# Order of four TensorE tasks in the last slot of an image: transposes of normalised tokens ahead of those of attended rows

## The chip, the core and the metric

The kernel runs on one core of one Trainium2 chip (the chip has eight; the others are idle here). The metric is the device time of one execution in microseconds. The time of the kernel before is a median of 3 runs: 7873.46 us, from 7872.43 to 7874.43.

## What is computed

The input is 32 images of 32 x 32 tokens with 128 channels. The reference adds to x a two-pass window attention, and then, token by token, a layer of four experts whose two best are chosen by scores from a graph attention over 524288 random edges. Cut to what matters here:

```python
x = x + window_attention(ln(x))          # windows of 8x8, plain, then shifted by 4 with a mask
t = tokens(x)                            # 32768 tokens
n = ln(t)
h = (n @ W_gat)                          # graph features, 4 heads x 4 experts
e = leaky_relu(a_src[src] + a_dst[dst])  # one score for each edge and head
scores = layernorm(segment_softmax_sum(e, h[src], dst) + b_gat).mean(heads)
out = t + sum_over_top2(w[e] * (gelu(n @ W1[e] + b1[e]) @ W2[e] + b2[e]))
```

Attention goes over 8 heads of 16 channels, in 16 windows of 64 tokens for each image. Its second pass takes the output of the first, rolled by (-4, -4), and its result is rolled back.

## The kernel before

It is written by hand, engine by engine, with semaphores, in three blocks one after the other. `attention` (L256) computes the attention and sorts the edges by their target. `edges` (L1176) reads the sorted keys, gathers the source rows by indirect DMAs and computes the four experts for all tokens. `combine` (L1720) gathers the sums and adds the two best experts. The change lies in `attention` alone.

**Trips and slots.** Every engine runs the same loop: trips n, one for each image, and in each 8 slots j, one for each pair of windows. Two streams are under way: A is the first pass for image n, B the second pass for image n - 2 (`LAG`, L371). In a slot TensorE (the block from L774 on) runs first the attention proper, a pipeline over three slots: `scores` of this slot's window pair (L881), `turn`, which transposes the exponentials of two slots ago (L902), and `weigh`, the product with the values of three slots ago (L914). After these come the slot's tasks (L948).

VectorE takes the maximum of the scores (`less_maximum`, L1125) and subtracts it (L1127), and every second slot normalises an output (L1111, L1114); the rest of its time in a slot it fills with a planned number of operations of the sort (L1035, L1040). ScalarE computes Exp (L751), evicts the transposed exponentials into pT (L758), and evicts the output of each task. GpSimd computes a few small numbers for the normalisation, SyncE issues the DMAs.

**Tasks.** A task is one PSUM bank's worth of TensorE work that ScalarE then evicts. The tasks of each slot stand in the table `SLOT_TASKS`, and after those of the table come the slot's sort turns (at most two; `place_sort`, L184, hands them out): transposes of sort keys (L874) that ScalarE evicts with L710. The first row of the table is slot 0, the last is slot 7:

```python
        SLOT_TASKS = [["Av0", "Bv0"],
                      ["Ak1", "Bk1", "Aq1"],
                      ["Bq1", "Av1", "Bv1"],
                      ["FT0", "FT1", "Ao1", "Bo1"],
                      ["Ak0", "Aq0"],
                      ["CH0", "CZ0"],
                      ["Bk0", "Bq0", "CZ1"],
                      ["Ao0", "Bo0", "CT0", "CT1"]]
```

- `Ao0`, `Bo0` (`attended`): four transposes each of normalised attention rows in att (L828). ScalarE evicts A's into ywin, the input windows of the second pass, with twelve small copies (L659 to L661), and B's into attB with six (L649 to L652).
- `CT0`, `CT1` (`tiles`): four transposes each of normalised tokens (L852), evicted into tnT with one copy each (L681). CT0 and CT1 belong to image n - 4. From tnT come the graph features (`CH0`, L861, one trip later in slot 5), and SyncE stores it to HBM (L519).
- `Av0`, `Bv0` in the next slot: values of the two streams (L819), evicted into vx (L632, L633).
- `Bk0` in slot 6: K rows of stream B (L807), which eight DMAs move on into km (L467) for the scores of the next trip's slot 0.

**Two banks by turn.** All tasks share the two banks `misc[0]` and `misc[1]`. The tasks are numbered in the order of the table, and this number gives bank and turn (L401 to L406):

```python
                for t in tasks_of(n, j):
                    i = len(place)
                    place[t if t[0] == "S" else (t, n - LAG[t])] = (i % 2, i // 2 + 1)
```

TensorE waits before a task until ScalarE has emptied the task before last, which used the same bank, and then counts `s_full` up (L789 to L793, L948 to L950):

```python
            def take(n, task):
                b, k = where(n, task)
                if k > 1:
                    pe.wait_ge(s_free[b], k - 1)
                return misc[b]
```

ScalarE waits for `s_full` and counts `s_free` up with its last copy. Both engines go through the table in the same order, and each runs its instructions in the order in which they stand. Whether the scores of the next slot can start thus hangs on the tasks ahead of them.

Of the kernel before, what the change touches and what calls it, by code (L numbers as in the profile page):

```python
# [255 lines left out]
def attention(nc, x, w_qkv, b_qkv, w_o, b_o, w_gat, att_src, att_dst, edge_index, x2_out, tnT_out, node_rows, sorted_keys):  # L256
# [8 lines left out]
    with ExitStack() as ctx:  # L265
# [6 lines left out]
        def sem(name):  # L272
# [94 lines left out]
                      ["Ak0", "Aq0"],  # L367
                      ["CH0", "CZ0"],
                      ["Bk0", "Bq0", "CZ1"],
                      ["Ao0", "Bo0", "CT0", "CT1"]]  # L370
        LAG = {"Av0": 0, "Bv0": 2, "Ak1": 0, "Bk1": 2, "Aq1": 0, "Bq1": 2, "Av1": 0, "Bv1": 2,  # L371
               "FT0": -1, "FT1": -1, "Ao1": 1, "Bo1": 3, "Ak0": -1, "Aq0": -1, "CH0": 5,
               "Bk0": 1, "Bq0": 1, "CZ0": 3, "CZ1": 3, "Ao0": 0, "Bo0": 2, "CT0": 4, "CT1": 4, "A": 0, "B": 2}
# [1563 lines left out]
def window_attention_graph_experts(nc, x, w_qkv, b_qkv, w_o, b_o, w_gat, att_src, att_dst, b_gat,  # L1937
                                   gamma, beta, w1, b1, w2, b2, edge_index, out):
    def dram(name, shape, dt=F32):
        return nc.dram_tensor(name, shape, dt, kind="Internal").ap()  # L1940

    sorted_keys = dram("sorted_keys", (1 + SORTED, 1))
    x2_rows = dram("x2_rows", (IMAGES, TOKENS, P))
    tokens_t = dram("tokens_t", (IMAGES, P, TOKENS))
    node_rows = dram("node_rows", (IMAGES, TOKENS, NROW))
    state_rows = dram("state_rows", (SORTED + P, NROW))
    expert_out = dram("expert_out", (IMAGES, TOKENS // UNIT, UNIT, EXPERTS * P))

    attention(nc, x, w_qkv, b_qkv, w_o, b_o, w_gat, att_src, att_dst, edge_index, x2_rows, tokens_t, node_rows, sorted_keys)

    with nc.sbuf_tensor("end_index", [P, HI], I32) as endi:
        edges(nc, sorted_keys.bitcast(I32), node_rows.rearrange("i t d -> (i t) d"), edge_index, tokens_t,
              w1, b1, w2, b2, state_rows, expert_out, endi)
        combine(nc, state_rows, endi, expert_out, x2_rows, b_gat, gamma, beta, out)
# [23 lines left out]
```

## Time and profile before

| | us |
|---|---|
| median of 3 runs | 7873.46 |
| the profiled execution, its own time | 7884.25 |
| its span, first to last instruction | 7882.7 |
| busy in the span: PE | 3944.5 |
| PEld (weight loads) | 2512.1 |
| DVE | 4962.2 |
| ACT | 2084.2 |
| POOL | 4886.4 |

Busy times are sums over all three blocks, in which different engines are at their limits; what happens in the attention block is read from the stretch up to about 1980 us. The engines are TensorE (PE, its weight loads PEld), VectorE (DVE), ScalarE (ACT), GpSimd (POOL) and SyncE (SP). In a timeline a row begins with its start and its length in us; an idle time of the engine ahead of it stands at the row's end in brackets with what ended it. Matmul ends are modelled, so starts are the safer numbers. ACT's instructions overlap a little, so that one starts before the end of the one ahead.

### The profile page before, as it was taken

To read this page: it belongs to the slowest core of one execution; us is meant where nothing else is said; L and a number is where in the kernel's file an instruction comes from. 1 tells how busy PE (TensorE), PEld (TensorE's weight loads), DVE (VectorE), ACT (ScalarE), POOL (GpSimd) and SP (SyncE) were. 2 spreads that over 40 slices of the span, in tenths; PEclk is the share of its full clock that TensorE was granted. 3 is DMA by queue.
4 is the path that set the end of the run, shared out by engine and by line. 5 is a ranking of instruction groups with operands and counts; after the bars stand their busy time and mean duration, and the time that the engine had idled before them with its cause. 6 is when DMAs were issued, how large, how long until landed. Compare 5 with 4: busy or idle time off the path is not lost. (4 is left out here: it accounts for less than half of the span.)

```text
span 7882.7 us, 90264 instructions
## 1 busy us (share of the span) xinstructions
PE 3944.5 (50%) x32089; PEld 2512.1 (32%) x32216; DVE 4962.2 (63%) x6509; ACT 2084.2 (26%) x4059; POOL 4886.4 (62%) x5602
## 2 busy tenths in 40 slices
PE   5889999987343343334334334334333433433347
PEld 3666666665222122122222212212212222221123
DVE  9999999988455455455455445545545545544568
ACT  4777777775111111111111111111111111111100
POOL 4222222212777777777777777777777777777674
PEclk8999999998666666666666666666666666666578
DMA  1222222211111111111111111111111111111189
GB/s 51 56 60 59 54 60 61 63 51 57 46 44 33 33 39 38 33 37 39 33 33 44 33 33 44 33 33 39 38 33 38 38 33 33 44 33 33 33 251 276
DMA packets 503673, 417.68 MB, mean 53 GB/s; under 512 B 160547, under 2 KB 400339, under 8 KB 502867
## 3 DMA queue, kind: packets, MB, share of 16 engines
q1 hardware_dynamic: 355842, 356.89, 14.4%
q0 software_dynamic: 147552, 56.96, 6.3%
q8 instruction: 190, 3.11, 0.2%
q14 instruction: 89, 0.72, 0.0%
HBM read 203.44 MB, written 176.45 MB: 48 GB/s over the span
## 5 line engine op out<-in xcount | busy, mean ns | idle before, releaser
L1622 POOL DMA_INDIRECT edge_G<-node_rows,edge_src x4352 | 4141.1, 952 | 1326.3 <-issue 1326.3
L1677 PE MATMUL edge_hbank<-edge_xt,edge_w 128*128 128x512 f32 x1024 | 703.2, 841 | 2782.1 <-ACT edge_hid L1647 2768.0
L1426 DVE TENSOR_TENSOR edge_oh<-edge_wbank,edge_dlf 128x3072 bf16<-128x3072 f32 x512 | 1681.8, 3350 | 47.1 <-PE edge_cbank L1702 32.1
L1383 DVE COPY edge_O<-edge_O 128x24 f32<-128x24 f32 x64 | 11.6, 181 | 2373.5 <-DMA edge_G<-node_rows,edge_src 2373.5
L1677 PEld LDWEIGHTS edge_hbank<-edge_xt,edge_w 128*128 128x128 f32 x1024 | 248.0, 270 | 3201.6 <-ACT edge_hid L1647 3056.3
L1702 PE MATMUL edge_cbank<-edge_oh 128*128 128x256 bf16 x4096 | 815.3, 369 | 640.6 <-DVE edge_oh L1426 639.9
L1657 ACT ACTIVATE edge_w<-edge_w 128x272 f32<-128x272 f32 x64 | 27.5, 429 | 4074.1 <-DVE edge_w L1397 4074.1
L569 POOL TENSOR_TENSOR attn_nw<-attn_st 128x8 f32<-128x8 f32 x64 | 42.4, 662 | 1413.2 <-DVE attn_st L1024 1413.2
L1702 PEld LDWEIGHTS edge_cbank<-edge_oh 128*128 128x128 bf16 x4096 | 479.4, 126 | 952.7 <-DVE edge_oh L1426 812.8
L1035 DVE TENSOR_TENSOR attn_keys<-attn_keys 128x1024 f32<-128x1024 f32 (+1 forms) x340 | 477.2, 1403 | 8.7 <-DVE attn_keys L1040 0.5
L1040 DVE TENSOR_TENSOR attn_keys<-attn_keys 128x1024 f32<-128x1024 f32 (+1 forms) x340 | 476.0, 1400 | 0.1
L1691 PE MATMUL edge_ybank<-edge_w,edge_hid 128*128 128x128 f32 x4096 | 474.3, 277 | 0.0
L1691 PEld LDWEIGHTS edge_ybank<-edge_w,edge_hid 128*128 128x128 f32 x4096 | 462.1, 192 | 26.1 <-ACT edge_hid L1647 26.1
L1647 ACT ACTIVATE edge_hid<-edge_hbank,edge_b1c 128x512 f32<-128x512 f32 x512 | 345.2, 687 | 238.7 <-PE edge_hbank L1677 237.9
L1125 DVE TENSOR_REDUCE attn_mx<-attn_score 128x16 f32<-128x1024 f32 (+1 forms) x272 | 314.3, 1156 | 88.6 <-PE attn_score L892 51.1
L892 PE MATMUL attn_score<-attn_km,attn_qT 64*64 64x256 f32 x4096 | 292.5, 399 | 85.9 <-DVE attn_S L1127 78.1
L1127 DVE TENSOR_TENSOR attn_S<-attn_score,attn_mx 128x1024 f32<-128x1024 f32 (+1 forms) x272 | 316.0, 1162 | 9.3
L1819 PE MATMUL comb_total<-comb_ye,comb_ident 128*128 128x512 f32 x512 | 240.8, 634 | 159.9 <-DVE comb_ye L1913 81.4
L926 PE MATMUL attn_out<-attn_vx,attn_pT 128*64 128x34 f32 x8192 | 298.0, 228 | 13.8 <-DVE attn_att L1114 13.8
L758 ACT ACTIVATE attn_pT<-attn_turn 128x1024 f32<-128x1024 f32 (+1 forms) x272 | 268.1, 986 | 128.8 <-PE attn_turn L911 127.1
L911 PE MATMUL attn_turn<-attn_ident,attn_S 128*128 128x128 f32 x2048 | 292.7, 286 | 0.8 <-ACT attn_pT L758 0.8
L1836 POOL DMA_INDIRECT comb_srow<-state_rows,end_index x256 | 241.9, 945 | 78.1 <-issue 78.1
(281 smaller groups left out, 6378.9 us busy)
## 6 DMA issues: line engine op xcount, KB each, us to landing
edge_G<-node_rows,edge_src POOLq DMA_INDIRECT x4352, 2.3
expert_out<-edge_yo SPq DMA_DIRECT2D x64, 1024.0 KB, 4.3
comb_ye<-expert_out SPq DMA_DIRECT2D x32, 2048.0 KB, 13.7
state_rows<-edge_O SPq DMA_DIRECT2D x64, 816.0 KB
attn_km<-attn_kT SPq DMA_DIRECT2D x1024, 32.0 KB, 2.0
attn_xin<-in_x SPq DMA_DIRECT2D x32, 512.0 KB, 4.3
attn_xres<-in_x SPq DMA_DIRECT2D x32, 512.0 KB, 5.3
x_rows<-attn_x SPq DMA_DIRECT2D x32, 512.0 KB, 3.3
```

The source lines that it names most:

```text
L911: last = pe.transpose(turn_bank[:, st, g * P:(g + 1) * P], src, ident[:, :])
L926: last = pe.matmul(out_bank[e * WTOK:(e + 1) * WTOK, j % OUT_SLOTS, c:c + VW], pT[j % 2][:, st, g, e * WTOK:(e + 1) * WTOK], vx[st][:, 2 * ...
L1035: return dve.tensor_tensor(out, a, b, ALU.min)
L1040: return dve.tensor_tensor(out, a, b, ALU.max)
L1125: dve.tensor_reduce(top, scores, AX_X, ALU.max).then_inc(s_mx, 1)
L1127: dve.tensor_tensor(S[j % RING_S][:, :, lo:hi, :, :].rearrange("p a s h k -> p a (s h) k"), scores, top.unsqueeze(3).to_broadcast([P, 2, ( ...
L1426: dve.tensor_tensor(oh[:, r:r + WIDE, :, :].rearrange("p t k n -> p (t k) n"), iota.unsqueeze(1).to_broadcast([P, 3 * WIDE, P]), dlf[:, t: ...
L1622: pool.indirect_dma_start(G[b][:, t, :], None, node_rows, bass.IndirectOffsetOnAxis(ap=src[b][:, t:t + 1], axis=0)).then_inc(s_g[b][2 * t ...
L1647: act.activation(hid[:, k, :], hbank[k % 2][:, :], ACT.Gelu, bias=b1c[:, k:k + 1]).then_inc(s_ge, 1)
L1677: pe.matmul(hbank[k % 2][:, :], w1[:, k // HB, (k % HB) * P:(k % HB + 1) * P], xt[b][:, :], start=True, stop=True).then_inc(s_l1, 1)
L1691: last = pe.matmul(ybank[:, t, x * P:(x + 1) * P], hid[:, x * HB + h, t * P:(t + 1) * P], w2[:, x, h, :], start=False, stop=(x == EXPERTS ...
L1702: pe.matmul(cbank[:, 0:HI], oh[:, t % RING, 0, :], oh[:, t % RING, 1:3, :].rearrange("p k n -> p (k n)"), start=(t == 0), stop=(t == HC - ...
```

## The change

In the last row of the table the pair CT0, CT1 goes ahead of Ao0, Bo0. Nothing else is edited:

```diff
                       ["CH0", "CZ0"],
                       ["Bk0", "Bq0", "CZ1"],
-                      ["Ao0", "Bo0", "CT0", "CT1"]]
+                      ["CT0", "CT1", "Ao0", "Bo0"]]
```

From the table come the order on TensorE, that on ScalarE, and the banks; the sort plan counts tasks only by slot and stays as it was. VectorE, GpSimd and SyncE keep their order.

TensorE, a last slot without sort turns, from the product with the values (`weigh`) to the next slot's scores. Before:

```order
L926 MATMUL attn_out<-attn_vx0,attn_pT0 64x34 x8
L926 MATMUL attn_out<-attn_vx1,attn_pT0 64x34 x8
L828 MATMUL attn_misc0<-attn_ident,attn_att0 128x128 x4
L828 MATMUL attn_misc1<-attn_ident,attn_att0 128x128 x4
L852 MATMUL attn_misc0<-attn_ident,attn_normed 128x128 x4
L852 MATMUL attn_misc1<-attn_ident,attn_normed 128x128 x4
L892 MATMUL attn_score<-attn_km0,attn_qT00 64x256 x4
```

The same place with the change:

```order
L926 MATMUL attn_out<-attn_vx0,attn_pT0 64x34 x8
L926 MATMUL attn_out<-attn_vx1,attn_pT0 64x34 x8
L852 MATMUL attn_misc0<-attn_ident,attn_normed 128x128 x4
L852 MATMUL attn_misc1<-attn_ident,attn_normed 128x128 x4
L828 MATMUL attn_misc0<-attn_ident,attn_att0 128x128 x4
L828 MATMUL attn_misc1<-attn_ident,attn_att0 128x128 x4
L892 MATMUL attn_score<-attn_km0,attn_qT00 64x256 x4
```

The two pairs have changed places; each pair uses both banks, so the second pair waits for the evictions of the first.

ScalarE at the end of the same slot, from the last copies into attB to Exp (L751) and pT (L758) of the next slot. Before:

```order
L649 ACTIVATE attn_attB<-attn_misc1,attn_bfold 128x8x24
L651 ACTIVATE attn_attB<-attn_misc1,attn_bfold 128x8x4
L652 ACTIVATE attn_attB<-attn_misc1,attn_bfold 128x8x4
L681 ACTIVATE attn_tnT<-attn_misc0 128x512
L681 ACTIVATE attn_tnT<-attn_misc1 128x512
L751 ACTIVATE attn_S3<-attn_S3 128x1024
L758 ACTIVATE attn_pT0<-attn_turn 128x1024
```

With the change, at the slot's start, from Exp and pT to the first copies into ywin:

```order
L751 ACTIVATE attn_S2<-attn_S2 128x1024
L758 ACTIVATE attn_pT1<-attn_turn 128x1024
L681 ACTIVATE attn_tnT<-attn_misc0 128x512
L681 ACTIVATE attn_tnT<-attn_misc1 128x512
L659 ACTIVATE attn_ywin0<-attn_misc0 128x4x4x4
L660 ACTIVATE attn_ywin0<-attn_misc0 128x3x4x4
L661 ACTIVATE attn_ywin0<-attn_misc0 128x4x4
```

The two copies into tnT have moved from the end of the slot's evictions to their head; Exp of the next slot now follows the copies into attB.

TensorE, a last slot with two sort turns (L874). Before:

```order
L828 MATMUL attn_misc1<-attn_ident,attn_att0 128x128 x4
L828 MATMUL attn_misc0<-attn_ident,attn_att0 128x128 x4
L852 MATMUL attn_misc1<-attn_ident,attn_normed 128x128 x4
L852 MATMUL attn_misc0<-attn_ident,attn_normed 128x128 x4
L874 MATMUL attn_misc1<-attn_ident,attn_keys1 128x128 x4
L874 MATMUL attn_misc0<-attn_ident,attn_keys1 128x128 x4
L892 MATMUL attn_score<-attn_km0,attn_qT00 64x256 x4
```

With the change:

```order
L852 MATMUL attn_misc1<-attn_ident,attn_normed 128x128 x4
L852 MATMUL attn_misc0<-attn_ident,attn_normed 128x128 x4
L828 MATMUL attn_misc1<-attn_ident,attn_att0 128x128 x4
L828 MATMUL attn_misc0<-attn_ident,attn_att0 128x128 x4
L874 MATMUL attn_misc1<-attn_ident,attn_keys1 128x128 x4
L874 MATMUL attn_misc0<-attn_ident,attn_keys1 128x128 x4
L892 MATMUL attn_score<-attn_km0,attn_qT00 64x256 x4
```

The turns stand behind all four tasks in both; the bank of the last turn is now the one that Bo0 used, where it was CT1's.

## Rows read from the trace of the kernel before

**Rows 1.** The page's section 2: busy tenths in 40 slices of the span.

```profile
DVE  9999999988455455455455445545545545544568
POOL 4222222212777777777777777777777777777674
```

**Rows 2.** Busy us of each engine in a mid-stage stretch, granted clock, DMA share, GB/s.

```profile
core 0: us, PE busy (x) PEld busy (x) DVE busy (x) ACT busy (x) POOL busy (x), PEclk, DMA share, GB/s
1000.00:1200.00 200.00, 182.48 (x2468) 130.80 (x2477) 190.68 (x227) 158.22 (x363) 47.06 (x102) 1.00 0.23 60
```

**Rows 3.** Waits over the first stage: us in total, times, longest us.

```profile
PE attn_score L892 <- DVE attn_S L1127: 78.1, 61, 4.0
DVE attn_mx L1125 <- PE attn_score L892: 51.1, 30, 4.4
```

**Rows 4.** Timeline of PE, a last slot without sort turns.

```profile
984.49 1.09 PE L828 MATMUL attn_misc<-attn_ident,attn_att 128*128 128x128 f32 x8
986.53 0.66 PE L852 MATMUL attn_misc<-attn_ident,attn_normed 128*128 128x128 f32 x4 [0.94 <-ACT attn_ywin L661]
987.84 0.66 PE L852 MATMUL attn_misc<-attn_ident,attn_normed 128*128 128x128 f32 x4 [0.66 <-ACT attn_attB L652]
988.43 1.09 PE L892 MATMUL attn_score<-attn_km,attn_qT 64*64 64x256 f32 x16
...
992.39 0.81 PE L819 MATMUL attn_misc<-attn_wfold,attn_ywin 128*64 128x64 f32 x22
```

**Rows 5.** Timeline of ACT, the same slot and the start of the next.

```profile
985.19 0.22 ACT L659 ACTIVATE attn_ywin<-attn_misc 128x64 f32<-128x64 f32 x1 [0.62 <-PE attn_misc L828]
...
986.17 0.30 ACT L661 ACTIVATE attn_ywin<-attn_misc 128x16 f32<-128x16 f32 x1
...
987.36 0.43 ACT L652 ACTIVATE attn_attB<-attn_misc,attn_bfold 128x32 f32<-128x32 f32 x1
...
988.53 0.60 ACT L681 ACTIVATE attn_tnT<-attn_misc 128x512 f32<-128x512 f32 x1 [0.26 <-PE attn_misc L852]
989.03 1.05 ACT L751 ACTIVATE attn_S<-attn_S 128x1024 f32<-128x1024 f32 x1
990.58 1.02 ACT L758 ACTIVATE attn_pT<-attn_turn 128x1024 f32<-128x1024 f32 x1 [0.50 <-PE attn_turn L911]
992.61 0.60 ACT L632 ACTIVATE attn_vx<-attn_misc 64x512 f32<-64x512 f32 x1 [1.00 <-PE attn_misc L819]
```

**Rows 6.** Timeline of PE, a last slot with two sort turns.

```profile
1039.99 1.09 PE L828 MATMUL attn_misc<-attn_ident,attn_att 128*128 128x128 f32 x8
...
1044.69 0.66 PE L874 MATMUL attn_misc<-attn_ident,attn_keys 128*128 128x128 f32 x4 [0.20 <-ACT attn_tnT L681]
1045.28 1.09 PE L892 MATMUL attn_score<-attn_km,attn_qT 64*64 64x256 f32 x16
```

**Rows 7.** Timeline of ACT, two 512-column copies in a row in that slot.

```profile
1044.04 0.60 ACT L681 ACTIVATE attn_tnT<-attn_misc 128x512 f32<-128x512 f32 x1 [0.25 <-PE attn_misc L852]
1044.53 0.60 ACT L710 ACTIVATE attn_keys<-attn_misc 128x512 f32<-128x512 f32 x1
```

**Rows 8.** Timeline of DVE: row maxima that waited, in order of time.

```profile
474.48 1.22 DVE L1125 TENSOR_REDUCE attn_mx<-attn_score 128x16 f32<-128x1024 f32 x1 [2.32 <-PE attn_score L892]
...
932.07 1.22 DVE L1125 TENSOR_REDUCE attn_mx<-attn_score 128x16 f32<-128x1024 f32 x1 [0.73 <-PE attn_score L892]
...
975.34 1.23 DVE L1125 TENSOR_REDUCE attn_mx<-attn_score 128x16 f32<-128x1024 f32 x1 [0.62 <-PE attn_score L897]
...
1046.44 1.23 DVE L1125 TENSOR_REDUCE attn_mx<-attn_score 128x16 f32<-128x1024 f32 x1 [2.37 <-PE attn_score L892]
...
1440.41 1.23 DVE L1125 TENSOR_REDUCE attn_mx<-attn_score 128x16 f32<-128x1024 f32 x1 [1.90 <-PE attn_score L892]
...
1783.51 1.23 DVE L1125 TENSOR_REDUCE attn_mx<-attn_score 128x16 f32<-128x1024 f32 x1 [0.86 <-PE attn_score L892]
```

**Rows 9.** SP's eight K-row DMAs, the scores behind them, and DMA times from issue.

```profile
1430.00 5.93 SPq L467 DMA_DIRECT2D attn_km<-attn_kT  x8
...
1439.25 1.09 PE L892 MATMUL attn_score<-attn_km,attn_qT 64*64 64x256 f32 x16
...
DMA to landing us min/median/max: 1.9/2.0/3.8
```

## Prediction

> **What bounds the kernel now.** I read the 40 slices of the page first. VectorE (DVE) is at nine tenths for the first ten slices and at half afterwards, where GpSimd (POOL) takes over at seven [rows 1]. The change touches only the first of these two regimes, the attention stage: ten slices of 197 us. The stages are separate blocks and the second reads the keys that the first has sorted, so a microsecond that leaves the first stage leaves the total.
>
> Second, the busy times of a stretch in mid-stage: in 200 us VectorE works 190.7, TensorE (PE) 182.5, ScalarE (ACT) 158.2, at a granted clock of 1.00, which is the 2.4 GHz level [rows 2]. VectorE is nearest to its bound, but TensorE is close behind.
>
> Third, the table of waits over the stage: VectorE's row maximum (L1125) waits for the score matmuls (L892) 51.1 us in 30 waits [rows 3]. I went through them one by one: 25 stand at the start of an image, right behind the last slot of the image before, the slot that the change reorders. Two more are at the start of early images whose last slot lacks the four tasks, one (2.5 us) is inside an image, the rest is crumbs. In the same stage TensorE's scores wait 61 times for VectorE's subtraction [rows 3]. So the two engines take turns: VectorE is busy right through most images, and once an image TensorE makes it wait.
>
> Why there? Fourth view, the timeline of one such slot. TensorE runs the eight transposes of attended rows from 984.49, then idles 0.94 us until ScalarE has emptied the first bank into ywin, and 0.66 us until it has emptied the second into attB; only then do the two CT tasks run and the next scores start, at 988.43 [rows 4]. Both idle times end on an eviction in many small pieces: twelve for ywin, from 985.19 to 986.47, six for attB, until 987.79. An eviction of a CT bank is one instruction of 0.60 us [rows 5].
>
> **The change, part by part.** No instruction is added or removed; SyncE, GpSimd and VectorE have their old order. On TensorE and ScalarE the pair CT0, CT1 goes ahead of Ao0, Bo0. The misc banks go by turn, so CT0 and Ao0 now share one bank and CT1 and Bo0 the other, with the pair that is cheap to evict in front.
>
> *A last slot without sort turns.* From the start of the slot's first transposes, 984.49:
> - CT0 at 984.49, CT1 right behind. ScalarE starts on a bank 0.70 after its first transpose (984.49 to 985.19 [rows 4, 5]), so tnT's first half is copied from 985.19 to 985.79.
> - Ao0 may then run: a released bank is taken up 0.06 later (986.47 to 986.53 [rows 4, 5]), so at 985.85.
> - The second copy follows 0.49 behind the first (1044.04 to 1044.53 [rows 7]) and ends at 986.28; Bo0 starts at 986.34.
> - Scores start 0.59 after the last four transposes start (987.84 to 988.43 [rows 4]): at 986.93 instead of 988.43. TensorE gains **1.5 us**.
>
> The ends for this price: 1.6 above, for TensorE idles 0.94 + 0.66 there and cannot win more than that [rows 4]; 0 below, if the wait only moves on. I take 1.5, since each step has its own row.
>
> *What now comes late, and who is queued behind it.* Ao0 and Bo0 are evicted later: ywin from 986.55 for 1.28, attB until 1.32 after that, 989.15. Behind this eviction stand Exp of the last window pair on ScalarE, which starts at 988.9 where it started at 989.03 [rows 5], because the four evictions have the same total as before; and the use of the second bank by Bv0 on TensorE, which comes at 992.39 - 1.5 = 990.9 [rows 4], 1.7 us after the bank is free. Next on ScalarE pT idled 0.50 and vx 1.00 for TensorE [rows 5]; both now find their input earlier. The readers of ywin and attB come a trip later. I cost the delay at nothing. If that cover were gone, Bv0 would give part of the 1.5 back.
>
> Earlier scores also need the K rows of stream B, moved by DMA just before. The tightest case: eight DMAs issued from 1430.00 to 1435.93, each landing 2.0 us (median) after its issue [rows 9], the last issued about 0.6 before the end, so landed near 1437.4; it can be some tenths more. Scores of that image would start at 1439.25 - 1.5 = 1437.75, A's before B's. It just fits, and the others have a microsecond more. The transfer of tnT to HBM leaves SyncE nearly 3 us earlier, and nobody in this stage reads its copy there.
>
> *A last slot with sort turns.* Nine last slots have two turns of sort keys (L874) as fifth and sixth task. There the same steps give: Ao0 at 1041.35, ywin out at 1043.33, attB out at 1044.65, and the second turn, which needs attB's bank, at 1044.70. Before, it started at 1044.69 [rows 6]. The scores stay at 1045.28. All four evictions must be done before the last turn, in whatever order, so the gain is **zero**, and VectorE's wait there (2.37 us in this one [rows 8]) stays.
>
> Here a rule of the Trainium skill weighs. The page Perfetto Trace Analysis, section Optimizing Tensor Performance, asks that independent matmul groups rotate through PSUM banks so that one group's evacuation overlaps the next group's matmuls. By it, two banks and the same four evictions would leave the order without effect, and the sum would be zero in every slot: rival 1. The turn slots fit it; the others do not, since the bank that Bo0 takes at 986.34 is wanted again only at 990.9.
>
> *The sum.* VectorE gains the smaller of 1.5 us and its wait.
> - Seven image starts without turns where it waits 1.70 to 2.60 us (first and last: 2.32 and 1.90 [rows 8]): 7 x 1.5 = 10.5.
> - Seven where it waits 0.70 to 1.26 (first 0.73, last 0.86 [rows 8]; all seven 6.8): 6.8.
> - After two of the latter (0.73 each) TensorE does not wait for VectorE in that whole image. It keeps the 0.77 it has in hand, removing a wait of 0.62 in slot 6 [rows 8] and 0.1 at the next start: 2 x 0.75 = 1.5.
> - The starts of the last two images of stream B, waits of 0.21 and 0.72; the second is cut to 0.4 by its K rows: 0.6.
>
> Together **19.4 us**. In the remaining images (early ones above all) VectorE does not wait at the start and gains nothing. The profiled execution took 7884.25 us (span 7882.7), so it would become 7864.9. The runs shown have a median 10.8 below that execution, 7873.46, and so 7873.46 - 19.4 = **7854**. With 1.4 or 1.6 per slot the 9 starts that are limited by TensorE (seven, and the two with a remainder) move it by 0.9 either way.
>
> **Rivals.**
> 1. *The wait only moves*: each 1.5 us turns up again in front of Bv0, or TensorE stands on ScalarE all along. For it: ScalarE is busy 158 of 200 us [rows 2], and the slots with turns behave so. Against it: the 1.7 us left before Bv0. Time: 7873. The page of the Trainium skill named above would have it come out this way.
> 2. *Half of it is lost behind the start.* K rows land late, or VectorE, earlier by 1.5, meets scores of slot 1 or 2 that are no earlier. For it: the tight DMA case, and TensorE busy 91% of the stretch [rows 2]. Against it: TensorE is moved earlier by at least as much as VectorE. About 10 us: 7863.
> 3. *TensorE is the bound throughout.* Then each of 19 starts gives 1.5 us, also where VectorE shows little wait: 28, so 7845. Against it: TensorE waits 61 times for VectorE [rows 3].
> 4. *Slower: two hand-overs in place of one.* Now each attended bank waits for a copy and then for its own transposes, with ScalarE idle in between, and Exp and the sort turns stand behind. My steps give an idle of 0.26 us, as before (988.53 minus the end of the copy ahead). If it grew by x in all 28 slots, 28x would be lost; from x = 0.7 the 19.4 are gone, from x = 1.25 the kernel is 15.7 slower. At 1.25: 7889. Against it: hand-overs of 0.06 and 0.70 in the rows.
> 5. That the change does nothing is excluded: the order on both engines is changed in every last slot from image four on.
>
> **How the numbers follow.** A measurement of this kernel can tell 0.2%, 15.7 us, from no change; the forecast of 19.4 is beyond it, though not by much. My forecast gets 0.66, rival 3 0.06, so faster 0.72. Rival 2 (0.10) and rival 1 (0.12) are within 0.2%: 0.22. Rival 4: 0.06. The predicted time is the forecast's, 7854. The range from 7846 to 7868 takes in the forecast with both prices of the slot, rival 2, and half of rival 3; outside are rival 1, rival 4 and the rest, about 0.2.
>
> **What would show it.** In the changed profile TensorE's last slots should read: normalised tokens' transposes eight in a row, Ao0's after an idle of about 0.3 behind tnT, Bo0's close behind, scores about 2.45 us after the slot's first transposes instead of 3.94. The wait of the row maximum for L892 should fall from 51 us to some 33, with those behind turns unchanged, and the start of the second stage's iota on GpSimd should come about 19 us sooner. I am wrong if the idle reappears on Bv0 or on the key DMAs, if turn slots get longer, or if VectorE's waits vanish while the stage ends at the same time.

## The result, and the profile after

| measurement | before, median us (runs) | changed, median us (runs) | ratio [95% interval] |
|---|---|---|---|
| first | 7873.34 (6) | 7845.62 (6) | 0.9965 [0.9954, 0.9975] |
| second (`again`, below) | 7871.29 (26) | 7848.11 (9) | 0.9973 [0.9963, 0.9983] |
| third (`after_fourth`, below) | 7873.85 (9) | 7848.58 (5) | 0.9965 [0.9952, 0.9979] |

The change is faster: by 27.7, 23.2 and 25.3 us. Forecast were 19.4 us and 7854, with a range from 7846 to 7868; the first median lies 0.4 us below that range. The profiled execution of the changed kernel took 7848.45 us (span 7846.9).

*The last slot without sort turns.* TensorE's timeline of the changed kernel, one such slot, answers to [rows 4]:

```profile
975.16 1.09 PE L852 MATMUL attn_misc<-attn_ident,attn_normed 128*128 128x128 f32 x8
976.50 1.15 PE L828 MATMUL attn_misc<-attn_ident,attn_att 128*128 128x128 f32 x8 [0.25 <-ACT attn_tnT L681]
977.58 1.09 PE L892 MATMUL attn_score<-attn_km,attn_qT 64*64 64x256 f32 x16
...
980.59 0.61 PE L819 MATMUL attn_misc<-attn_wqkv,attn_wmaj 128*64 128x64 f32 x14
```

From the first transposes to the next scores it is 977.58 - 975.16 = 2.42 us, where it was 3.94; the two idle times of 0.94 and 0.66 have become one of 0.25. The value projections (L819) follow without an idle time ahead of them. ScalarE's timeline of the same slot answers to [rows 5]:

```profile
975.85 1.09 ACT L681 ACTIVATE attn_tnT<-attn_misc 128x512 f32<-128x512 f32 x2 [0.62 <-PE attn_misc L852]
977.19 0.23 ACT L659 ACTIVATE attn_ywin<-attn_misc 128x64 f32<-128x64 f32 x1 [0.25 <-PE attn_misc L828]
...
979.36 0.44 ACT L652 ACTIVATE attn_attB<-attn_misc,attn_bfold 128x32 f32<-128x32 f32 x1
979.53 1.21 ACT L751 ACTIVATE attn_S<-attn_S 128x1024 f32<-128x1024 f32 x1
980.48 1.18 ACT L758 ACTIVATE attn_pT<-attn_turn 128x1024 f32<-128x1024 f32 x1
981.76 0.60 ACT L632 ACTIVATE attn_vx<-attn_misc 64x512 f32<-64x512 f32 x1
```

Exp starts 979.53 - 975.16 = 4.37 us after the slot's first transposes, 4.54 before; pT and vx, which idled 0.50 and 1.00 us for TensorE in [rows 5], now follow at once. The late evictions hold up nobody.

*The last slot with two sort turns.* TensorE's timeline of the changed kernel answers to [rows 6]:

```profile
1029.15 1.09 PE L852 MATMUL attn_misc<-attn_ident,attn_normed 128*128 128x128 f32 x8
1030.49 1.14 PE L828 MATMUL attn_misc<-attn_ident,attn_att 128*128 128x128 f32 x8 [0.25 <-ACT attn_tnT L681]
1032.53 0.66 PE L874 MATMUL attn_misc<-attn_ident,attn_keys 128*128 128x128 f32 x4 [0.90 <-ACT attn_ywin L661]
1033.84 0.66 PE L874 MATMUL attn_misc<-attn_ident,attn_keys 128*128 128x128 f32 x4 [0.66 <-ACT attn_attB L652]
1034.43 0.88 PE L892 MATMUL attn_score<-attn_km,attn_qT 64*64 64x256 f32 x12
```

The two idle times have only moved, from ahead of the CT tasks to ahead of the turns, and the scores come 5.28 us after the first transposes, where it was 5.29.

*VectorE.* Three row maxima at the start of a trip in the changed kernel (in order: behind a slot without turns, again one, behind a slot with turns) answer to the first, none and the fourth of [rows 8]; a row without brackets did not wait. The second of these waited 1.89 us before:

```profile
472.90 1.23 DVE L1125 TENSOR_REDUCE attn_mx<-attn_score 128x16 f32<-128x1024 f32 x1
978.74 1.22 DVE L1125 TENSOR_REDUCE attn_mx<-attn_score 128x16 f32<-128x1024 f32 x1 [0.38 <-PE attn_score L892]
1035.59 1.23 DVE L1125 TENSOR_REDUCE attn_mx<-attn_score 128x16 f32<-128x1024 f32 x1 [2.38 <-PE attn_score L892]
```

The table of VectorE's waits in the first stage (us in total, times, longest) answers to [rows 3]:

```profile
DVE attn_mx L1125 <- PE attn_score L892: 32.4, 20, 4.4
DVE attn_mx L1125 <- PE attn_score L897: 31.8, 18, 7.4
```

The wait for L892 fell from 51.1 to 32.4 us, by 18.7. The second row had no counterpart ahead of the prediction. It is the wait for the same scores where the last matmul of the group adds the mask (L897); before it read:

```profile
DVE attn_mx L1125 <- PE attn_score L897: 37.0, 20, 6.5
```

*The end of the stage.* GpSimd's first instruction of the second stage, before and then with the change:

```profile
1980.28 0.19 POOL L1595 IOTA edge_posi<- 128x68 int32 x1 [12.81 <-POOLq L265]
```

```profile
1955.10 0.19 POOL L1595 IOTA edge_posi<- 128x68 int32 x1 [12.72 <-POOLq L265]
```

The stage ends 25.2 us sooner, not 19. So 6 us of these were not in the sum. A wait that was not in it either shows where most of them lie. TensorE in slots 3 to 5 of trip 32 (trips counted from 0; the recorded expectations below call a trip an image), before:

```profile
1852.64 0.66 PE L926 MATMUL attn_out<-attn_vx,attn_pT 128*64 128x34 f32 x16 [2.02 <-DVE attn_att L1114]
...
1856.36 1.13 PE L892 MATMUL attn_score<-attn_km,attn_qT 64*64 64x256 f32 x8 [2.04 <-DVE attn_S L1127]
...
1864.69 3.61 PE L861 MATMUL attn_misc<-attn_wgat,attn_tnT 128*128 128x24 f32 x16
1868.52 1.92 PE L839 MATMUL attn_misc<-attn_xres,attn_ident 128*128 128x512 f32 x2 [0.22 <-issue]
```

And with the change:

```profile
1832.50 0.91 PE L926 MATMUL attn_out<-attn_vx,attn_pT 128*64 128x34 f32 x16 [2.03 <-DVE attn_att L1114]
...
1843.89 1.96 PE L861 MATMUL attn_misc<-attn_wgat,attn_tnT 128*128 128x24 f32 x16
...
1845.91 1.02 PE L839 MATMUL attn_misc<-attn_xres,attn_ident 128*128 128x512 f32 x2
```

In slot 5 the same instructions (L861, L839) took nearly twice as long before. The busy times of stretches in this trip, with TensorE's granted clock (PEclk), before:

```profile
core 0: us, PE busy (x) PEld busy (x) DVE busy (x) ACT busy (x) POOL busy (x), PEclk, DMA share, GB/s
1854.90:1871.90 17.00, 15.32 (x92) 11.74 (x94) 11.62 (x15) 8.43 (x25) 0.00 (x0) 0.50 0.05 7
1871.90:1884.60 12.70, 11.20 (x109) 7.15 (x109) 9.54 (x18) 8.42 (x19) 0.54 (x3) 1.00 0.19 51
```

And with the change:

```profile
1832.80:1842.90 10.10, 9.20 (x70) 6.46 (x67) 8.95 (x12) 6.84 (x27) 0.00 (x0) 0.50 0.04 12
1842.90:1860.00 17.10, 16.12 (x155) 11.16 (x154) 14.12 (x23) 10.57 (x23) 0.31 (x2) 1.00 0.17 40
```

TensorE's granted clock fell to half (0.50, the 1.2 GHz level) for 17 us before and for 10 with the change. It fell at 1854.9 before, in the second of the two idle times of 2 us, and with the change at 1832.7, close to the end of the one of 2.03 us. VectorE's next row maximum waited for this, before and then with the change:

```profile
1874.20 0.69 DVE L1125 TENSOR_REDUCE attn_mx<-attn_score 128x8 f32<-128x512 f32 x1 [6.51 <-PE attn_score L897]
```

```profile
1849.91 0.69 DVE L1125 TENSOR_REDUCE attn_mx<-attn_score 128x8 f32<-128x512 f32 x1 [2.36 <-PE attn_score L897]
```

That is 4.15 us at one place, behind slots that the change does not touch.

### The profile page after: what moved, and what is told of

It reads as the page before. It is cut to its first block and busy times, and to the rows that moved or that the text cites. A ratio compares the mean times of both kernels' runs of the same rounds, so it can differ in the third digit from the quotient of the medians.

```text
span 7846.9 us, 90391 instructions
## 1 busy us (share of the span) xinstructions
PE 3956.6 (50%) x32216; PEld 2512.8 (32%) x32216; DVE 4960.7 (63%) x6509; ACT 2081.8 (27%) x4059; POOL 4879.0 (62%) x5602
## 5 line engine op out<-in xcount | busy, mean ns | idle before, releaser
L1677 PE MATMUL edge_hbank<-edge_xt,edge_w 128*128 128x512 f32 x1024 | 725.1, 866 | 2752.2 <-ACT edge_hid L1647 2737.9
L1677 PEld LDWEIGHTS edge_hbank<-edge_xt,edge_w 128*128 128x128 f32 x1024 | 254.7, 275 | 3187.0 <-ACT edge_hid L1647 3032.9
L1125 DVE TENSOR_REDUCE attn_mx<-attn_score 128x16 f32<-128x1024 f32 (+1 forms) x272 | 313.9, 1154 | 64.6 <-PE attn_score L892 32.4
L892 PE MATMUL attn_score<-attn_km,attn_qT 64*64 64x256 f32 x4096 | 293.9, 400 | 93.0 <-DVE attn_S L1127 85.9
L758 ACT ACTIVATE attn_pT<-attn_turn 128x1024 f32<-128x1024 f32 (+1 forms) x272 | 270.7, 995 | 121.7 <-PE attn_turn L911 120.1
L1836 POOL DMA_INDIRECT comb_srow<-state_rows,end_index x256 | 242.3, 947 | 78.1 <-issue 78.1
```

The lines of the kernel that those rows point to most:

```text
L1125: dve.tensor_reduce(top, scores, AX_X, ALU.max).then_inc(s_mx, 1)
L1677: pe.matmul(hbank[k % 2][:, :], w1[:, k // HB, (k % HB) * P:(k % HB + 1) * P], xt[b][:, :], start=True, stop=True).then_inc(s_l1, 1)
L1836: pool.indirect_dma_start(srow[k % 2][:, t, :], None, state_rows, bass.IndirectOffsetOnAxis(ap=ix[:, at:at + 1], axis=0)).then_inc(s_rows[ ...
```

## The experiments

**The change again.** The changed kernel, unaltered, measured with the next three on one chip.

> The changed kernel once more, unaltered. Theory (slots): the 1.5 us that TensorE gains in each last slot without sort turns account for about 20 us by the time image 32 starts, and a second profile will show that again within 0.5 us; the other 5 us by which the first stage ended sooner in the profile come from TensorE's half-clock stretches in trips 27 and 32 (before: 10.24 and 17.07 us long, after: 13.65 and 10.24), whose length may differ from one execution to the next. So the median lies near 7846, and the stage's end may move by some us against the first profile of the changed kernel (1955.1). Rival (steady): the extra 5 us belong to the change, and the stage ends at 1955 again, with the same stretches.

Measured: 7848.11 us, ratio 0.9973 [0.9963, 0.9983]. The wait of L1125 for L892 is 32.8 us in 19 waits. The gain holds. The first stage ended at 1951.3 us here, 3.8 us sooner than in the first profile; trip 27, 4.7 us shorter, had half clock for 3.4 us instead of 13.7. In trip 32 it lasted 10.2 us again.

**The new order only where there are no sort turns.**

```diff
-            return [t for t in SLOT_TASKS[j] if active(t, n)] + turn_tasks.get((n - FIRST_STEP) * PAIRS + j, [])
+            turning = turn_tasks.get((n - FIRST_STEP) * PAIRS + j, [])
+            order = ["Ao0", "Bo0", "CT0", "CT1"] if j == PAIRS - 1 and turning else SLOT_TASKS[j]
+            return [t for t in order if active(t, n)] + turning
```

> The new order only in last slots that have no sort turns; the nine with turns keep the old one. Theory (slots): turn slots gain nothing by the new order, so this is as fast as the changed kernel: 7846, within 3 us, and the row maximum still waits 32 us for the score matmuls. Rival (all slots): a part of the gain comes from the nine turn slots, a third of 28 us if all slots give the same; then 7855.

Measured: 7850.21 us, 0.9968 [0.9956, 0.998], the change's own ratio. The wait for L892 is 32.8 us.

**The new order only in the nine slots with turns.** The same edit with `and not turning`.

> The new order only in the nine last slots that have sort turns, the old one in all others. Theory (slots): as slow as the kernel before, 7873 within 3 us, and the row maximum waits 51 us for the score matmuls, as before. Rival (all slots): about 9 us faster, 7864.

Measured: 7875.44 us (11 runs), 1.0006 [0.9997, 1.0015]. The wait for L892 is 53.6 us, as large as before. Together with the run above: the slots without turns carry the gain, those with turns none of it that can be measured.

**Half of it.** One cheap and one dear eviction by turns:

```diff
-                      ["CT0", "CT1", "Ao0", "Bo0"]]
+                      ["CT0", "Ao0", "CT1", "Bo0"]]
```

> Order CT0, Ao0, CT1, Bo0 in every last slot: only one CT ahead. Theory (slots): in a last slot without turns Bo0 waits for ywin alone, and the next scores start 3.1 us after the slot's first transposes, where the kernel before had 3.94 and the changed one about 2.45; TensorE gains 0.8 per slot, VectorE the smaller of this and its wait, together 11 to 12 us by image 32, so 7861 give or take 4 for the half-clock stretches. Rival (banks only): the order of four tasks that share two banks does not count, or any order with a CT ahead gives the whole: 7873, or 7846.

Measured: 7858.22 us, 0.9981 [0.9972, 0.999]; the wait for L892 is 39.6 us in 23 waits. TensorE's timeline of a last slot without turns in this kernel:

```profile
977.72 0.66 PE L852 MATMUL attn_misc<-attn_ident,attn_normed 128*128 128x128 f32 x4
978.21 0.60 PE L828 MATMUL attn_misc<-attn_ident,attn_att 128*128 128x128 f32 x4
979.06 0.66 PE L852 MATMUL attn_misc<-attn_ident,attn_normed 128*128 128x128 f32 x4 [0.25 <-ACT attn_tnT L681]
980.25 0.66 PE L828 MATMUL attn_misc<-attn_ident,attn_att 128*128 128x128 f32 x4 [0.53 <-ACT attn_ywin L661]
980.84 1.09 PE L892 MATMUL attn_score<-attn_km,attn_qT 64*64 64x256 f32 x16
```

Of the dear evictions only ywin's is still waited for, by Bo0. The scores come 980.84 - 977.72 = 3.12 us after the first transposes, between 2.42 and 3.94, and the time lies between those of the two orders. What is gained follows the time at which the last bank comes free.

**The sort turns between the pairs.** If that is right, the turn slots can be had too: there the last turn waits for Bo0's bank, which is the last to be emptied.

```diff
-            return [t for t in SLOT_TASKS[j] if active(t, n)] + turn_tasks.get((n - FIRST_STEP) * PAIRS + j, [])
+            turning = turn_tasks.get((n - FIRST_STEP) * PAIRS + j, [])
+            if j == PAIRS - 1:
+                return [t for t in ("CT0", "CT1") if active(t, n)] + turning + [t for t in ("Ao0", "Bo0") if active(t, n)]
+            return [t for t in SLOT_TASKS[j] if active(t, n)] + turning
```

> In the last slot: CT0, CT1, then the two turns of sort keys where there are any, then Ao0, Bo0. It removes from the turn slots what kept their gain at zero: the last turn there needs the bank that Bo0's slow eviction leaves. Theory (the four evictions in the order of cheap ones first; each hand-over as in the traces): scores of the image behind a turn slot start about 3.8 us after the slot's first transposes instead of 5.29 (1045.28 - 1039.99 before), 1.5 us earlier; the nine waits behind such slots (2.83, 3.24, 3.24, 2.37, 2.60, 2.14, 4.37, 1.04, 2.38) each fall by the smaller of 1.5 and themselves: 8 x 1.5 + 1.0 = 13 us below the changed kernel, that is about 7835 (7828 to 7840). Slots without turns are untouched. Rival: with ywin and attB later still, Exp on ScalarE or Bv0 on TensorE gives the gain back: equal to the changed kernel, 7848.

Measured: 7838.33 us beside 7878.8 of the kernel before, 0.995 [0.9937, 0.9964]. TensorE's timeline of a last slot with turns in this kernel (its lines stand three further down: L855 is CT, L877 the turns, L831 Ao0 and Bo0, L895 the scores):

```profile
1023.43 1.09 PE L855 MATMUL attn_misc<-attn_ident,attn_normed 128*128 128x128 f32 x8
1024.77 1.15 PE L877 MATMUL attn_misc<-attn_ident,attn_keys 128*128 128x128 f32 x8 [0.25 <-ACT attn_tnT L684]
1026.11 1.15 PE L831 MATMUL attn_misc<-attn_ident,attn_att 128*128 128x128 f32 x8 [0.19 <-ACT attn_keys L713]
1027.19 1.09 PE L895 MATMUL attn_score<-attn_km,attn_qT 64*64 64x256 f32 x16
```

Scores 3.76 us after the first transposes, forecast 3.8. VectorE's waits for them over the stage in this kernel:

```profile
DVE attn_mx L1128 <- PE attn_score L895: 19.0, 19, 2.9
```

That is 13.4 us less than in the changed kernel (32.4), and 13 were worked out. To set the two side by side on one chip, both were measured again:

> The changed kernel again, on the same chip as the next one, so that the two can be set beside each other. Theory: 0.996 to 0.9975 of the kernel before, as in the first two measurements, and the profile's images 6 to 26 without or with one stretch at a granted clock of 0.50. Rival: the two earlier measurements (27.7 and 23.2 us) were high by chance, and it comes out at the forecast's 19.4 us, 0.9975 or above.

> The order CT, sort turns, Ao0 and Bo0 again, beside the changed kernel. Its first profile lost 13 us against the changed kernel in the waits behind turn slots, as worked out. Theory: 10 to 14 us under the changed kernel of this batch. Rival: the difference of the first measurement came from that batch, and the two agree within 5 us.

Measured: the changed kernel 7848.58 us (0.9965 [0.9952, 0.9979]), this one 7834.56 (0.9947 [0.9933, 0.9961]), 14.0 us less by their medians. The intervals of the two ratios overlap a little, but each of its five runs (7832.56 to 7840.67) is shorter than each of the changed kernel's five (7843.99 to 7855.24). It beats both kernels.

**More profiles of the same kernels**, for the 6 us beyond the forecast. Nothing is edited in them, except that the last is the order in the turn slots alone; it is also "the run ahead" in the expectation for the fourth profile of the kernel before.

> The kernel before, unaltered: a second profile of it. Theory (what the changed kernel gained beyond the forecast's terms is TensorE's granted clock): stretches at a granted clock of 0.50 stand behind the idle time in last slots without turns here too (472 and 759 us in the first profile, none in the changed kernel between images 6 and 26), at places that vary between executions; without them the start of an image costs 0.7 to 0.9 less. The stretch near 1855 us, 17 us long in the first profile, comes out shorter (7 to 10 us), the first stage then ends near 1973 to 1977 us instead of 1980.3, and the second stage takes 5500 to 5505 us instead of 5511. Rival (the excess lies in the order of instructions): the first stage ends at 1980 again, with the same lengths of images as in the first profile.

> The kernel before, unaltered: a third profile, to see which stretches at a granted clock of 0.50 repeat. Theory: one to three of them behind last slots without turns between images 6 and 26, each 3.4 us long and worth 0.7 to 0.9; first stage's end between 1972 and 1981. Rival: the same places and the same end as in the first profile.

> The changed kernel, unaltered: a third profile. Theory: no stretch at a granted clock of 0.50 between images 6 and 26, images 6 to 26 as long as in the first two profiles of it within 0.1 us each, and all that differs (up to 6 us) in images 27 to 29 and 32 to 33, where such stretches have varied from 3.4 to 13.7 us. Rival: images 6 to 26 vary by as much as those of the kernel before.

> The kernel before, a fourth profile. Theory as for the run ahead: image 32 can come out without the long stretch (42.8 us). Rival: 17.1 us and 47.4 us a fourth time, which would make it a property of the old order.

> The new order in the nine turn slots alone, a second profile. In image 32 the three profiles of the kernel before have a stretch of 17.1 us at a granted clock of 0.50, and the first profile of this one a stretch of 6.8, with the same instructions in the same order there on TensorE. Theory (the stretch depends on when TensorE arrives, not on the order of its tasks): it varies between executions of this kernel too, and image 32 is 47.4 us long this time or 42.8 again; its time stays that of the kernel before, 7870 to 7880. Rival (the order in the turn slots removes it): 42.8 us again, and 4.5 us below the kernel before.

Measured: 7884.86, 7876.44, 7853.18, 7873.47 and 7870.27 us, one run each. With those above there are four profiles of either kernel. The length of a trip is taken from its first row maximum to the next trip's; L1595 ends the table:

| part of the first stage, us | before: mean (lowest to highest) | changed | difference | forecast |
|---|---|---|---|---|
| up to trip 4 | 255.3 (254.4-256.7) | 255.6 (254.7-256.1) | +0.3 | 0 |
| trips 4, 6 to 26, 30, 31 | 1349.1 (1347.9-1350.0) | 1328.9 (1326.9-1332.1) | -20.2 | -19.0 |
| trips 5, 27 to 29 | 234.3 (232.0-236.8) | 232.9 (231.7-234.7) | -1.4 | 0 |
| trip 32 | 47.44 (47.42-47.46) | 42.89 (42.46-43.30) | -4.55 | -0.4 |
| trip 33 and the rest | 95.6 (95.3-95.9) | 95.8 (95.1-98.0) | +0.2 | 0 |
| start of the second stage | 1981.7 (1979.9-1984.3) | 1956.1 (1951.3-1962.0) | -25.6 | -19.4 |

What follows:
- The expectation for trip 32 was wrong. In all four profiles of the kernel before it is 47.4 us long, with the same stretch of 17.1 us at half clock. It was expected to come out shorter, and the stage to end at 1973 to 1977 us in the second profile and at 1972 to 1981 in the third; it ended at 1984.3 and 1982.3.
- The expectation of trips 6 to 26 free of half clock in the changed kernel held in the first two profiles, not in the third and fourth. In these trips the four profiles of the kernel before have 2, 1, 1 and 1 stretches at half clock, those of the changed kernel 0, 0, 1 and 3, so that the clock there does not explain the difference between the kernels. What a single stretch costs shows at the start of trip 8 in the first profile of the kernel before: TensorE's scores there, behind the idle of 0.65 us, took 1.99 us instead of 1.09 (TensorE's timeline):

```profile
471.86 0.66 PE L852 MATMUL attn_misc<-attn_ident,attn_normed 128*128 128x128 f32 x4 [0.65 <-ACT attn_attB L652]
472.44 1.99 PE L892 MATMUL attn_score<-attn_km,attn_qT 64*64 64x256 f32 x16
```

In the stretch from 472.5 its granted clock (the last column but two) was half:

```profile
472.50:475.90 3.40, 3.40 (x24) 2.31 (x24) 1.39 (x2) 1.54 (x2) 2.97 (x9) 0.50 0.38 154
```

The row maximum behind it waited 2.32 us [rows 8]; in the other three profiles of this kernel 1.46, 1.44 and 1.44. So 0.87 of that row was clock, not order. The changed kernel's fourth profile has such a stretch in trip 7 (from 453.7) and waits 0.92 us at the start of trip 8, where its other three wait nothing. Taking of each trip in the table's second row the shortest of four, the difference is 19.8 us.
- The order in the turn slots alone has a short trip 32 in both profiles (42.8 and 43.0 us; half clock for 6.8 and 10.2), though last slots without turns, the one ahead of trip 32 among them, have their old order in it. The task order there thus does not make the long stretch. Its two profiled runs took 7870.4 and 7870.3 us, but the first of them is the shortest of 11 runs, whose median is 7875.44. The interval of its ratio, 0.9997 to 1.0015, goes from 2 us shorter to 12 longer than the kernel before and does not take in 4.5 us. The rival that the order in the turn slots takes 4.5 us away is borne out for trip 32 in the profiles, and not for the time.
- Behind the first stage the profiles take 5892 to 5902 us before and 5892 to 5896 with the change (means 5896.5 and 5893.5). So the 35.8 us between the two first profiled executions (7884.25 and 7848.45) are not the gain of the change: 10.6 of them lie behind the first stage, within what the kernel before varies by itself.

## Why the prediction missed, step by step

The first median fell out of the range by 0.4 us, and the other two (7848.11 and 7848.58) lie inside it, so on which side of the edge a median came was scatter. The intervals of the second and third ratio also take in the 19.4 us. That the change gave more than its sum is shown by the stage in the profiles, 25.6 us shorter in the mean of four.

**What bounds the kernel: right.** The start of a trip, where VectorE waits for scores behind the last slot, was the place.

**The price of a slot without turns, 1.5 us: right.** 3.94 - 2.42 = 1.52. The idle ahead of Ao0 is 0.25 where 0.26 was worked out.

**What comes late costs nothing: right.** Exp, pT, vx and the value projections are on time, and the change adds one wait of TensorE for K-row DMAs, 0.48 us at the start of trip 33 (1859.31), where the sum had cut the gain for it.

**Slots with turns gain zero: right**, by `turns_only` and by the waits of 2.37 and 2.38 us. "In whatever order" holds only as long as the turns come last: with the turns in the middle the same evictions let the scores start 1.5 us sooner. The Trainium skill's rule (page Perfetto Trace Analysis, section Optimizing Tensor Performance), that groups rotate through PSUM banks so that evictions overlap the next group, is kept by all these orders alike. It says nothing of their order; that they would take one time was the prediction's reading of it. `half`, the change and `turns_between` stand at 0.9981, 0.9965 and 0.995. The measurement decides: here, with evictions of unequal length, the order counts as well.

**The sum: right where it had terms.** 19.0 us were forecast for trips 4 to 31, the table's second row has 20.2, and 19.8 with the shortest trips. One of the "seven image starts" at 1.5 (the start of trip 8) was a wait of 1.44 with half clock on top, which changes the term by 0.06. The crumbs left out, about 0.1 us each in some eight trips, make up the rest.

**The step that failed** is a term of the sum, "The starts of the last two images of stream B, waits of 0.21 and 0.72 ...: 0.6". It priced trip 32 by VectorE's waits for L892 alone and put TensorE's clock there at nothing, without a reason. The two starts did give about 0.5 (the wait at trip 32's start fell from 0.21 to nothing; its last slot took 3.37 us instead of 3.68). But trip 32 became 4.55 us shorter in the mean of four profiles: in slots 3 to 5 TensorE runs at half clock for 17.1 us before and for 6.8 to 10.2 us with the change. The prediction names a granted clock of 1.00 in mid-stage [rows 2]; at the stage's end the same trace has 0.77 (the last column but two):

```profile
1800.00:2000.00 200.00, 143.76 (x1377) 102.42 (x1379) 155.41 (x251) 99.35 (x233) 44.42 (x81) 0.77 0.24 68
```

The second row of VectorE's waits, 37.0 us for L897 with a longest of 6.5, stood beside the first, and the sum took nothing from it. The forecast thus had no term for the clock, and its range none either: the low end, 7846, came from half of rival 3 and would have needed some 4 us more room.

What shortens the stretch is not settled. TensorE does the same instructions in slot 5 in the same order in all kernels. The stretch is 17.1 us in all four profiles of the kernel before and 6.8 or 10.2 us in all ten of the other orders, and among these is the one that has the old order ahead of trip 32. What differs is the point of the work at which the clock falls: in the four profiles of the kernel before within 0.1 us of the start of VectorE's fourth row maximum in the trip (1854.89 in the first), in the ten others 0.3 us behind it or 0.7 to 0.8 us ahead (6.8 us at half clock) or 1.0 to 2.6 us ahead (10.2 us). That point was not set by itself in any run, so its part is not shown, and why the old order meets the same one four times stays open.

Of the 25.6 us in the profiles about 20 are therefore the mechanism of the prediction and 4 to 5 the stretch in trip 32; the remaining microsecond is within the scatter of trips 27 to 29. The three measurements gave 25.4 us on average. That the stretch has the same share in runs without a profile is not shown: `turns_only` has the short trip 32 in both profiles and no shorter median.

**The rivals.** The wait that only moves (7873) is out, by all three intervals. Half lost behind the start (7863) is out, too: the one new wait found in the changed kernel is the 0.48 us above, and trips 4, 6 to 26, 30 and 31 gave 20.2 us of the 19.0 forecast. TensorE as the bound (7845) has the right time and the wrong reason: TensorE still waits 85.9 us for VectorE's subtraction in the stage, 78.1 before [rows 3], and the starts of trips without a wait gained about 0.1 at most, not 1.5. The slower rival would have needed an idle of 0.26 + 0.7 between copies and transposes; it is 0.25.

## What to carry to other kernels

In this kernel, and as a thing to try where tasks share a few PSUM banks by turn: put the tasks that are cheap to evict in front and those that are dear to evict last, as long as the banks of the dear ones are not wanted again at once; what counts is how early the next urgent matmul's last predecessor gets its bank. Before a sum is closed, price every row of the bounding engine's waits and the granted clock at the stage's ends as well as in its middle, and take the wait at one place from more than one profile where a stretch of half clock may stand in it.

## What was unexpected of the hardware

TensorE's half clock followed idle times as short as 0.94 and 0.65 us one behind the other (472.5), and 2.0 us (trip 32); behind most idle times of that kind it did not come. Its length at one and the same place, trip 32, was 17.1 us in all four profiles of the kernel before and 6.8 or 10.2 us in the ten profiles of the other orders. At trip 27's idle time of 3.16 us it lasted 13.7 us in the changed kernel's first profile and 3.4 in the second (the trip took 64.1 and 59.4 us).
